# Two narrow attentions: scores in array quarters, double-buffered keys, output projection in another bank, mask and first keys loaded a layer earlier

### Which function is being tuned?

```python
def _L2_xattn_ref(x_q, x_kv, wq, bq, wk, bk, wv, bv, wo, bo):   # H = 16, HD = 8
    q = (jnp.einsum('bsd,ed->bse', x_q, wq) + bq).reshape(b, sq, H, HD)
    k = (jnp.einsum('bsd,ed->bse', x_kv, wk) + bk).reshape(b, skv, H, HD)
    v = (jnp.einsum('bsd,ed->bse', x_kv, wv) + bv).reshape(b, skv, H, HD)
    q, k = _rope_interleaved(q), _rope_interleaved(k)
    scores = jnp.einsum('bqhd,bkhd->bhqk', q, k) / jnp.sqrt(jnp.asarray(HD, q.dtype))
    attn = jax.nn.softmax(scores, axis=-1)
    ctx = jnp.einsum('bhqk,bkhd->bqhd', attn, v).reshape(b, sq, D)
    return jnp.einsum('bsd,ed->bse', ctx, wo) + bo

def _L3_xattn_ref(values, keys, query, mask, Wo, bo):            # no projections of q, k, v
    energy = jnp.einsum('nqhd,nkhd->nhqk', q, k)
    energy = jnp.where(mask == 0, jnp.float32(-1e+20), energy)
    attn = jax.nn.softmax(energy / scale, axis=3)
    out = jnp.einsum('nhqk,nkhd->nqhd', attn, v).reshape(n, q_len, HEADS * HEAD_DIM)
    return out @ Wo.T + bo

x = x + jnp.tanh(g_xattn[2]) * _L2_xattn_ref(_layernorm(x), ctx_1024, ...)
x = x + jnp.tanh(g_ffn[2]) * _L2_ffn_ref(_layernorm(x), ...)
x = x + jnp.tanh(g_xattn[3]) * _L3_xattn_ref(ctx_1024, ctx_1024, _layernorm(x), mask, Wo, bo)
x = x + jnp.tanh(g_ffn[3]) * _L3_ffn_ref(_layernorm(x), ...)
```

### Which lines change?

1. Scores: a tile's four matmuls use 64 rows and 64 columns of the array each instead of 128 rows and 64 columns. The upper 64 rows hold heads 0 to 7, the lower ones heads 8 to 15. The mask is added for both halves ahead of them.
2. The keys tile now is `[P, 2, G, 2, 8, SEQ]`: two halves for alternate groups, and 8 key blocks for each partition instead of 16. One transfer for each head covers a whole group (16 for a group, before 32).
3. The projected output goes to `misc` instead of `po`, with new waits around it (`misc_free`); the values of a tile wait for the copy of the tile before out of `po`, not for its residual.
4. ScalarE copies the transposed probabilities ahead of the transposed output.
5. At the start of the first attention the eight projections of q and k of two groups go to eight different banks; the clearing of the value tile moves behind the first rotations (first attention) and the first copy of queries (second).
6. The mask and the first group's keys of the second attention are loaded in `l2_ffn` (issued while its third group is handled); VectorE turns the mask to bfloat16 there.

```diff
-                for u in range(GROUPS):
-                    for pair in range(2):
-                        if own:
-                            sp.wait_ge(kr_ready, count(u + 1))
-                        after(sp, score_done, (u - 1) * G + 2 * pair + 2)
-                        ...
-                        for h in range(H):
-                            r = slice(h * HD, (h + 1) * HD)
-                            keys = kr[r, u % 2, tokens] if own else core.ctxT[r, ...]
-                            sp.dma_start(km[r, tiles, :, h, :]..., keys...).then_inc(km_loaded[pair], 16)
+                for u in range(0 if own else 1, GROUPS):
+                    if own:
+                        sp.wait_ge(kr_ready, count(u + 1))
+                    after(sp, score_done, (u - 1) * G)
+                    keys = kr[:, u % 2, :] if own else core.ctxT[:, u * GT:(u + 1) * GT]
+                    load_keys(sp, km, u % 2, keys, range(H), km_loaded[u % 2])
...
+def load_keys(eng, km, half, keys, heads, loaded):
+    for h in heads:
+        r = slice(h * KEY_DIM, (h + 1) * KEY_DIM)
+        eng.dma_start(km[r, half, :, :, h % 8, :].rearrange("p t b k -> p (t b) k"),
+                      keys[r, :].rearrange("p (n k) -> p n k", k=SEQ)).then_inc(loaded, 16)
...
-                    for b in range(2):
-                        ins = nc.tensor.matmul(s[b * SEQ:(b + 1) * SEQ, cols],
-                                               qT[:, half, t * P + b * SEQ:t * P + (b + 1) * SEQ],
-                                               km[:, t, b, bank * C:(bank + 1) * C, :].rearrange("p a k -> p (a k)"),
-                                               start=own, stop=True, skip_group_check=True)
+                    for b in range(2):
+                        for a in range(2):
+                            ins = nc.tensor.matmul(score[t % 2][b * SEQ:(b + 1) * SEQ, a * 512:(a + 1) * 512],
+                                                   qT[a * 64:(a + 1) * 64, half, t * P + b * SEQ:t * P + (b + 1) * SEQ],
+                                                   km[a * 64:(a + 1) * 64, half, t, b, :, :].rearrange("p a k -> p (a k)"),
+                                                   start=own, stop=True, skip_group_check=True)
+                    ins.then_inc(score_done, 1)
...
                 def values(n, g, half, t):
                     pe.wait_ge(pT_ready, count(n + 1))
-                    pe.wait_ge(res_done, count(n))
+                    after(pe, oT_ready, n)
...
-                    nc.tensor.matmul(po[:, y_at], oT[:, :], wo, start=True, stop=True).then_inc(y_done, 1)
+                    nc.tensor.matmul(misc[:, y_at], oT[:, :], wo, start=True, stop=True).then_inc(y_done, 1)
+
+                def misc_free(n, g, t, left):
+                    after(pe, res_done, n)
+                    if t == 0:
+                        if own and left > 0:
+                            pe.wait_ge(v_ready, count(g * 4 + 8))
+                        else:
+                            after(pe, ns.ready, g - 1)
+                    elif own and left > 1:
+                        if t == 1:
+                            pe.wait_ge(q_read, count(g * 2 + 5))
+                        else:
+                            pe.wait_ge(k_read, count(g * 2 + 3 + t))
...
+                        if ahead:
+                            mask(*at)
                         turn_out(n)
                         if ahead:
-                            scores(*at, 0)
+                            scores(at[3], at[2])
+                        misc_free(n, g, t, left)
                         project_out(n)
-                        if ahead:
-                            scores(*at, 1)
                         if own:
+                            if t in (1, 2) and left > 1:
+                                pe.wait_ge(res_done, count(n + 1))
                             if t == 1 and left > 1:
                                 project_q(g + 2, 1)
...
                     for u in range(2):
-                        ...
-                        project_k(u, 0)
-                        project_k(u, 1)
-                        pe.wait_ge(k_read, count(u * 2 + 2))
-                        project_q(u, 0)
-                        project_q(u, 1)
+                        for kind in range(2):
+                            for i in range(2):
+                                project_first(u, i, kind)
...
-                        copy_oT(n)
                         if left > 0 or t + 1 < G:
                             copy_pT(n + 1)
+                        copy_oT(n)
...
 # l2_ffn, SyncE
+                    if u == 2:
+                        sp.dma_start(mask_in[:, :, :], d["mask"].rearrange("(n p) k -> p n k", p=P))\
+                            .then_inc(mask_loaded, 16)
+                        load_keys(sp, km, 0, core.ctxT[:, 0:GT], range(KEY_HEADS), keys_loaded[0])
...
 # l2_ffn, VectorE
+                    if g == 5 and c == 10:
+                        dve.wait_ge(mask_loaded, 16)
+                        nc.vector.tensor_scalar(mask_bf[:, :, :], mask_in[:, :, :], 0, NEG, ALU.is_equal, ALU.mult)
```

More of the change, by code:

```diff
@@ L1838, in _ @@
                 pool.wait_ge(d2_ready, count(E))
-                nc.gpsimd.memset(km[:, :, :, :, :], 0.0).then_inc(km_zero, 1)
+                nc.gpsimd.memset(km[:, :, :, :, :, :], 0.0).then_inc(km_zero, 1)
                 pool.wait_ge(km_zero, count(1))
@@ L2068, in _, with keys_in, narrow_attention @@
                         add_to_x(i - 1)
-def narrow_attention(core, nc, d, k, own, km):
-    H, HD = 16, 8
+KEY_HEADS, KEY_DIM = 16, 8
+KEYS = 16 * KEY_HEADS
+def load_keys(eng, km, half, keys, heads, loaded):
[3 more added lines that the diff above has]
+                      keys[r, :].rearrange("p (n k) -> p n k", k=SEQ)).then_inc(loaded, 16)
+def keys_in(u, half):
+    return u * (KEYS // 2) + KEYS - half * (KEYS // 2)
+def narrow_attention(core, nc, d, k, own, km, km_loaded, mask_bf=None):
+    H, HD = KEY_HEADS, KEY_DIM
     C, W = H // 2, 2 * HD + 2
@@ L2103, in narrow_attention @@
         o_turned, oT_ready, y_done, res_done = sem("o_turned"), sem("oT_ready"), sem("y_done"), sem("res_done")
-        km_loaded = [core.sem(f"{pre}km_loaded{pair}") for pair in range(2)]
+        first_bank = lambda u, i, kind: (misc[:, :], score[0][:, 0:512], score[0][:, 512:1024], score[1][:, 0:512],
+                                         score[1][:, 512:1024], pT[:, 0:512], pT[:, 512:1024], po[:, :])[4 * u + 2 * kind + i]
         if own:
@@ L2112, in narrow_attention @@
         else:
[L2113 to L2115 removed]
+            x_measured = sem("x_measured")
         with nc.Block() as block:
@@ L2120, in _, with clear_values @@
                 core.renew(sp, k + 1)
-                if not own:
-                    sp.dma_start(mask_in[:, :, :], d["mask"].rearrange("(n p) k -> p n k", p=P)).then_inc(mask_loaded, 16)
-                for u in range(GROUPS):
-                    for pair in range(2):
-                        if own:
-                            sp.wait_ge(kr_ready, count(u + 1))
-                        after(sp, score_done, (u - 1) * G + 2 * pair + 2)
-                        tiles = slice(2 * pair, 2 * pair + 2)
-                        tokens = slice(2 * pair * P, (2 * pair + 2) * P)
-                        for h in range(H):
-                            r = slice(h * HD, (h + 1) * HD)
-                            keys = kr[r, u % 2, tokens] if own else core.ctxT[r, u * GT + 2 * pair * P:u * GT + (2 * pair + 2) * P]
-                            sp.dma_start(km[r, tiles, :, h, :].rearrange("p t b k -> p (t b) k"),
-                                         keys.rearrange("p (n k) -> p n k", k=SEQ)).then_inc(km_loaded[pair], 16)
+                for u in range(0 if own else 1, GROUPS):
[4 more added lines that the diff above has]
+                    load_keys(sp, km, u % 2, keys, range(H), km_loaded[u % 2])
             @block.gpsimd
             def _(pool):
[L2138 to L2142, removed]
+                def clear_values():
+                    nc.gpsimd.memset(v2[:, :, :, :, :, :], 0.0).then_inc(v2_zero, 1)
+                    pool.wait_ge(v2_zero, count(1))
+                    for q in range(2):
+                        nc.gpsimd.memset(v2[q * SEQ:(q + 1) * SEQ, :, :, :, :, 2 * HD + q], 1.0).then_inc(v2_zero, 1)
+                        pool.wait_ge(v2_zero, count(2 + q))
                 if own:
@@ L2162, in rotate_k @@
                     if not isinstance(u, int) or u > 1:
-                        for loaded in km_loaded:
-                            pool.wait_ge(loaded, (u - 1) * LOADED)
+                        pool.wait_ge(km_loaded[half], keys_in(u - 2, half))
                     nc.gpsimd.tensor_tensor(kr[:, half, :], by_cos[:, 0, :], by_sin[:, 0, :], ALU.add).then_inc(kr_ready, 1)
@@ L2205, in _ @@
                 if own:
+                    rotate_k(0, 0)
+                    rotate_q(0, 0)
                     stage_values(0)
```

(92 more changed lines are left out.)

4 lines of the change are left out of this document (2 added, 2 removed).

### What did one profiled run look like?

One profiled execution on the slowest core, in us unless ns is written; L12 is line 12 of the kernel. 1 busy time (PEld: TensorE's weight loads), 2 busy tenths in 40 slices (PEclk: granted clock), 3 DMA queues, 4 the chain that ended last, 5 costly groups with the idle time before them and its releaser, 6 DMA issues. The chain is left out here.

```text
span 2376.1 us, 40426 instructions
## 1 busy us (share of the span) xinstructions
PE 2071.0 (87%) x13353; PEld 1138.2 (48%) x13355; DVE 1656.1 (70%) x3378; ACT 861.2 (36%) x1527; POOL 609.0 (26%) x831
## 2 busy tenths in 40 slices
PE   4769999999999799999999899699969999669965
PEld 2634444444444366666666544245534444335531
DVE  4867777887788577777777589477746666446668
ACT  4521201210121166666666544133322222223335
POOL 4641110111011145554454422222200000212101
PEclk8569999999999899999999999699979999889966
DMA  4403221320332311111111000000022442300001
GB/s 104 150 1 73 55 54 36 72 54 19 71 69 58 116 33 36 32 35 31 34 32 33 17 0 1 3 12 12 11 52 64 108 106 61 72 12 13 12 3 36
DMA packets 131762, 106.46 MB, mean 45 GB/s; under 512 B 95400, under 2 KB 113704, under 8 KB 127152
## 3 DMA queue, kind: packets, MB, share of 16 engines
q1 hardware_dynamic: 131632, 104.84, 17.9%
HBM read 80.85 MB, written 2.97 MB: 35 GB/s over the span
## 5 line engine op out<-in xcount | busy, mean ns | idle before, releaser
L1021 PE MATMUL l0f_acc<-l0f_z,w_all 128*128 128x512 f32 x512 | 227.3, 606 | 15.0 <-DVE l0f_z L1229 15.0
L916 POOL TENSOR_TENSOR l0f_v<-l0f_val,l0f_top 64x256 f32<-64x256 f32 x128 | 78.2, 611 | 485.5 <-DVE l0f_val L1191 476.9
L970 PE MATMUL l0f_work<-w_all,l0f_xs 128*128 128x512 f32 x384 | 183.5, 600 | 15.2 <-DVE l0f_val L1186 14.5
L1021 PEld LDWEIGHTS l0f_acc<-l0f_z,w_all 128*128 128x128 f32 x512 | 98.6, 194 | 143.1 <-issue 122.3
L241 POOL TENSOR_SCALAR var_eps<-mean_var 128x4 f32<-128x4 f32 (+1 forms) x64 | 14.5, 227 | 544.8 <-DVE mean_var L225 543.0
L2265 PE MATMUL a_score<-keys_by_head,a_qT 128*64 128x512 f32 x512 | 143.7, 643 | 11.0 <-DMA keys_by_head<-w_all 11.0
L1191 DVE COPY_PREDICATED l0f_val<-l0f_oh,l0f_work 128x512 f32<-128x512 int32 x160 | 116.6, 729 | 23.7 <-PE l0f_work L970 7.5
L2757 DVE TENSOR_TENSOR l2f_hu<-l2f_act_g,l2f_pu 128x512 f32<-128x512 f32 x104 | 71.1, 683 | 66.0 <-ACT l2f_act_g L2683 64.7
L2632 PE MATMUL l2f_acc<-l2f_hid,w_all 128*128 128x512 f32 x208 | 107.4, 598 | 10.4 <-DVE l2f_hid L2763 10.4
L1687 DVE TENSOR_REDUCE l1x_ms_k<-l1x_sq_k 128x8 f32<-128x512 f32 x64 | 43.9, 686 | 103.2 <-ACT l1x_sq_k L1573 103.2
L2683 ACT ACTIVATE l2f_act_g<-l2f_pg 128x512 f32<-128x512 f32 x104 | 61.5, 594 | 149.5 <-PE l2f_pu L2624 137.6
(11 more groups left out here) (359 smaller groups left out, 4772.5 us busy)
## 6 DMA issues: line engine op xcount, KB each, us to landing
l0f_first_mask<-onehots SPq DMA_DIRECT2D x32, 512.0 KB, 5.6
w_all<-onehots SPq DMA_DIRECT2D x32, 512.0 KB, 11.6
l1x_v<-l1x_vr SPq DMA_DIRECT2D x256, 64.0 KB, 2.1
w_all<-combination SPq DMA_DIRECT2D x40, 256.0 KB, 5.5
w_all<-in_weights SPq DMA_DIRECT2D x1, 4640.0 KB, 17.4
l0x_m_b<-running_max SPq DMA_DIRECT2D x16, 256.0 KB, 4.5
keys_by_head<-w_all SPq DMA_DIRECT2D x256, 8.0 KB
keys_by_head<-ctxT_all SPq DMA_DIRECT2D x256, 8.0 KB
```

Source lines behind the costliest of these rows:

```text
L916: nc.gpsimd.tensor_tensor(v2[a * SEQ:(a + 1) * SEQ, t % 2, b, :, :], val[r, t % 2, :, :].rearrange("p (c a) k -> p c a k", a=2)[:, :, a, : ...
L970: nc.tensor.matmul(value_banks[e % 3][:, :], xs[:, t * P:(t + 1) * P], ve[:, e, :], start=True, stop=True).then_inc(ve_done, 1)
L1021: nc.tensor.matmul(acc[:, :], oe[:, n % E, n // E, :], z[:, n % Z, :], start=(n == 0), stop=(n == C * E - 1)).then_inc(acc_done, 1)
```

### How long did it take before?

| what | value |
|---|---|
| median of 3 runs | 2379.26 us (2378.14 to 2380.76) |
| profiled execution, its own time | 2378.33 us |
| its span in the trace | 2376.1 us |
| TensorE matmul busy | 2071.0 us (87%) |
| VectorE busy | 1656.1 us (70%) |
| ScalarE busy | 861.2 us (36%) |
| GpSimd busy | 609.0 us (26%) |
| mean granted TensorE clock | 0.924 of full speed |

### Faster or slower?

Run time went down by 3.1%.

The changed kernel takes 2306.50 us (median of 4 runs, 2303.06 to 2308.56) against 2379.31 us (2378.14 to 2380.76). The ratio is 0.9692, with a 95% interval of 0.9675 to 0.9709: 72.8 us less. The profiled execution took 2305.94 us, its span is 2304.1 us.

The account below looks back on a forecast made before the run. The prediction took TensorE to bound both narrow attentions, with exposed waits at their starts. Its terms, 20 + 43 + 18 + 8 - 1 = 88 us off 2379, gave 2291 us, with a range of 2262 to 2325 us.

Parts of the forecast that it names:

- Scores run four deep, 36 us off TensorE in each attention: Score matmuls of both attentions: quarters overlap four deep, taking some 72 us off TensorE, 36 us per stage.
- Second attention, a gain of 43: Second attention: 145 us estimated, floors 133 us TensorE and 118 VectorE; double-buffered keys end key waits; gain 43 us.
- Second attention's start, a gain of 18 less 1: Second attention's start: mask and first keys loaded in l2_ffn leave only a query copy, gain 18; loads and conversion cost about 1.
- First attention's start, a gain of 8 with the first score at 1539: First attention's start: projections wait for no reads, 16 key transfers replace 32; first score at about 1539, not 1547.8 us.
- First attention's loop, a gain of 20: First attention: 180 us estimated, as TensorE and VectorE each need 147 us and the shared bank adds waits; gain 20 us.
- The floor of 147 us for TensorE: First attention: TensorE would need 147 us once the quarters shorten the scores, as much as VectorE.
- The way to the other side: Row halves run in turn, shared bank adds about 1.5 us per first-attention tile, ending near 2395 us; chance of slower 0.02.

### Why the prediction came true as a sum, and where one term failed

The forecast was 2291 us (2262 to 2325); measured were 2306.5 us. Faster, in the range, 15 us short of the likeliest value, and one term carries nearly all of that: the loop of the first attention. Two other terms came out right in size while part of the reason given for them was wrong.

**What made the kernel faster.** Of the 72 us between the traces, 43.9 came from the second attention, 18.5 from the stretch ahead of it, 8.7 from the time of the first attention's first score, and 1.4 from the first attention behind it; 0.5 were lost in the last layer. With the score matmuls put back on all 128 rows and the rest of the change kept, the kernel took 2335.3 us instead of 2306.5: the quarters are worth 28.8 us, most of it in the second attention (164.0 against 188.0 us). They are the largest single cause. The loading of the mask and the first keys a layer earlier is next, with 18.5 us.

**Scores run four deep, 36 us off TensorE in each attention: right in depth, too large in time.** Eight instructions on quarters take the 1.09 us that four on halves took (1.08), and the mean of 658 ns for each of 512 in 74.8 us is 4.5 deep. The forecast read this off existing 64x64 matmuls of 64 columns, whose 1024 times 224 ns in 22.2 us are ten deep, so that row did not give the four. The score matmuls' busy time went from 143.7 to 74.8 us, but with full rows put back it was 129.0 us, not 143.7. There the eight instructions of a tile stand in one block and take 1.94 us, where before two blocks of four took 1.08 us each with the output projection between them. So the quarters took off 54 us, 27 in each attention (0.85 us a tile), and the 15 us left came without them. TensorE's total fell by 32.8 us in the second attention (180.2 to 147.4) and by only 19.8 us in the first (188.3 to 168.5), from the first score to the next layer.

**Second attention, a gain of 43: right in size (43.9), by other parts.** The forecast was the 36 us of the quarters and the end of the key waits, with no gain from the bank. The quarters brought 24.0 us. With the projected output moved back to the bank of the values in both attentions, the second took 169.6 us, against 160.6 us with that move in the first attention alone, and 19.85 us a group at full clock instead of 18.8; so the new bank and the freer values give 8 to 9 us. The remaining 11 to 12 us fit the end of the key waits, 15.5 us in the trace before after the first score and 0.2 us after; no run took that part out by itself. The stage also depends on the granted clock: the same second attention took 160.6 and 164.0 us in two kernels, and the difference lies in its last 22 to 25 us, at a mean granted clock of 0.83 and 0.65.

**Second attention's start, a gain of 18 less 1: right (18.5 together).** The mask and the first keys were there; TensorE's first wait went from 21.65 us for keys to 1.63 us for the query copy. TensorE's busy time over 291 us of `l2_ffn` is 281.8 us before and 282.0 us after, so the loads and the mask conversion cost it nothing that the trace shows.

**First attention's start, a gain of 8 with the first score at 1539: hit (8.7, at 1539.1), in part by luck.** From the copy that ends the layers ahead to the first score it was 31.1 us and is 20.2 us, a gain of 10.9; in the trace after, the layers ahead ended 2.2 us later, which hid the excess. One of the two reasons also does not hold: that 16 key transfers replace 32. The first score waited for only 16 before as well, and it waited for none of them, as the last projection ended later than they did. The projections no longer waiting for reads of one bank brought the gain. The 16 transfers are now what TensorE waits for, 9.17 us.

**First attention's loop, a gain of 20: wrong (1.4).** This is the step that failed: at full clock a group of four tiles took 25.26 us before and 25.33 us after. The forecast set TensorE's 147 us and VectorE's 147 us of busy time as floors and added waiting for the shared bank by guess. It did not follow the loop through the groups: a group's keys are projected late in one group and needed at the second tile of the next, and between lie the rotation (1.3 us), 16 transfers issued one after another (11.6 us) and the landing (1.5 us). TensorE's loads stood still there for 2.1 to 2.3 us a group; the changed order puts this wait ahead of the transposed output, and no run moved it back. The other part of the same loop got longer by the waits in the shared bank: the output projection waits for VectorE's read of a q, k or v projection, and the second half of q and k waits for VectorE's residual. Sending the keys of 4 heads instead of 16 (which leaves old keys in place for the other 12) brought the period from 25.3 to 24.3 us at full clock. Moving the projected output back to the values' bank in this attention alone brought it to 23.4. Both together brought 21.4 to 21.6, the whole kernel to 2283.3 us and the stage to 188.4 us. So the forecast's 20 us existed, and two waits took them, neither of which, taken away alone, gives back more than 2 us a group.

The floor of 147 us for TensorE was too low as well: it was busy 164.0 us of the 198.9 us that answer to the forecast's 200.2, at a mean granted clock of 0.93 against 0.98 before.

**What the waits of a bank are for.** In the bank of the projections they are needed for the data: the projections of q, k and v and the norm's transposes fill all 512 columns, the 128 of the projected output among them. In the values' bank the values and the projected output use different columns, and they wait all the same. The Trainium skill, PSUM — Partial Sum Buffer, section PSUM bank collisions raise a hardware error, says to guard PSUM by bank and quadrant of partitions with semaphores and not by address. No run here shows a collision; what this guard costs is shown, by the 11.5 us that the values of the second attention waited for residuals between 2075 and 2190 us with the output in their bank; with the output in the other bank they had no such wait.

**The way to the other side** had the quarters run one row half after the other, which the 1.09 us for eight rules out, and 1.5 us of waiting a tile; moving the output back gained 2 us a group of four tiles, 0.5 a tile. The terms it named, 48 us of waiting less the 25 us of the starts, give about 2402 us, not 2395.

**What stays open.** With 4 heads' keys sent instead of 16 the kernel fell by 18.5 us, more than 1 us for each group. By the traces its first attention is 13.5 us shorter: 7.6 us in five groups, of them 2.8 us in a single one that was granted 0.88 of the clock in the changed kernel, and 5.9 us in the last two groups, granted 0.84 there and 0.93 here. The remaining 4.3 us lie in the layers ahead, which that edit does not touch. Two edits together gave less in the whole time (23.3 us) than the two alone added up (34.2 us), though more in the period at full clock; groups at a lower granted clock make up part of this. Why the granted clock of these stretches differs between the kernels was not isolated, and neither was the share of the key double-buffering in the second attention.

### What carries over to other kernels?

Before a relieved engine is credited with its saved time, follow each operand that crosses a loop iteration (project, rotate, issue the transfers, land, use) and add its latency as a period of its own: here 14.4 us from one sum of keys to the wait for them and 10.9 us on to the next sum made the old 25.3 us again. A scratch bank that two producers share is a wait in both directions. The same move that gained 1.1 us a group in the second attention (only the norm's transposes share that bank there) cost the first 2 us a group. Where two waits bind one behind the other, take both away in one run as well as each alone, and compare periods of the loop at the same granted clock, not only the totals. And look at where a stage begins as well as where it ends: here the layers ahead, which no edit touched, ended up to 4.6 us apart from one kernel's trace to the next.

### What was not expected of the hardware?

A key transfer of 16 KB takes SyncE 0.686 us of issue in the median, and one of 8 KB took 0.686 us before: the issue time did not grow with the size here, so half as many transfers cost half the time.

Short spells at the lower of the two clock levels are worth whole microseconds in such a loop. In the changed kernel's 28.1 us group the second q projection at 1660.88 us took 2.07 us, where it took 1.12 us in the group before, and the values and transposes after it took 1.90 and 1.97 us for 1.11 and 1.09:

```profile
1659.75 0.49 PE L2315 MATMUL a_misc<-w_all,a_oT 128*128 128x128 f32 x2
1660.88 2.07 PE L2258 MATMUL a_misc<-xnT_all,w_all 128*128 x2 [0.64 <-DVE x_all L2491]
1662.88 1.90 PE L2304 MATMUL a_po<-a_v,a_probT 128*64 128x18 f32 x32
1664.71 1.97 PE L2292 MATMUL a_pT<-consts,a_prob 128*128 128x128 f32 x8
```

The spell came right after TensorE had stood 0.64 us waiting for VectorE's residual. The same wait of 0.63 us stands in the group before, and no spell followed it:

```profile
1635.54 1.12 PE L2258 MATMUL a_misc<-xnT_all,w_all 128*128 x2 [0.63 <-DVE x_all L2491]
```

So that wait alone is not the cause, and the cause was not found. The kernels with less waiting were not granted more: the fastest had three of five groups at 0.93. What 0.93 costs differs too: 2 us a group in the fastest kernel (23.6 for 21.6 us), at most 0.4 us in the one with the output moved back alone (23.5 to 23.7 for 23.4 us), where TensorE also waited for keys. The period at full clock ranked the variants; the totals mixed it with this.
